# Inverted softmax sums spread over the partitions by a matmul, weights added up and outputs scaled on VectorE

## The diff under test

The inverse is split into a high and a low part, which two DMAs put into rows `k` and `64 + k` of `inv_row` (zero elsewhere). A matmul with `spread` (ones in rows 0 and 1 for the first head's 64 columns, rows 64 and 65 for the second's) sums the parts and puts them on all partitions, in `ps_p`. VectorE multiplies `ot_raw` by it, straight from the bank; it also adds the turned weights up, one step after the exponential. `ot_raw` gets a third buffer, the steps at which TensorE uses `ps_p` move, and a copy in `split_max` becomes a minimum of a tile with itself. GpSimd keeps the triangles.

```diff
-        ot_raw, ot = sb("ot_raw", [P, CH, BANK]), sb("ot", [P, CH, BANK])
+        ot_raw, ot = sb("ot_raw", [P, 1 + 2, BANK]), sb("ot", [P, CH, BANK])
         sum_row, sum_col = sb("sum_row", [P, CH, BANK]), sb("sum_col", [P, CH, BANK // KQ])
-        inv_col, inv_row, inv = (sb("inv_col", [P, CH, BANK // KQ]), sb("inv_row", [P, CH, BANK]),
-                                 sb("inv", [P, CH, BANK]))
+        inv_col, inv_parts = sb("inv_col", [P, CH, BANK // KQ]), sb("inv_parts", [P, CH, 2, BANK // KQ], F32R)
+        inv_row, spread = sb("inv_row", [P, CH, BANK], F32R), sb("spread", [P, P], F32R)
...
-                    by_lane = inv_row[0:P:KQ, ch, :].rearrange("a (i e) -> a i e", i=KQ)
-                    sp.dma_start(by_lane, inv_col[:, ch, :]).then_inc(row_in[ch], 16)
-                    sp.wait_ge(row_in[ch], it * 16 + 16)
-                    for rows in heads:
-                        one = inv_row[rows.start:rows.start + 1, ch, :].unsqueeze(1).to_broadcast([1, KQ, BANK])
-                        sp.dma_start(inv[rows, ch, :], one).then_inc(inv_in[ch], 16)
+                    for k in range(2):
+                        by_lane = f32(inv_row[k:P:KQ, ch, :]).rearrange("a (i e) -> a i e", i=KQ)
+                        sp.dma_start(by_lane, f32(inv_parts[:, ch, k, :])).then_inc(row_in[ch], 16)
...
-                def scale_rows(it, ch):
-                    wait(inv_in[ch], it * 32 + 32)
-                    wait(raw_done, it * CH + ch + 1)
-                    wait(op_full, it * CH + ch + 1 - CH)
-                    nc.gpsimd.tensor_tensor(ot[:, ch, :], ot_raw[:, ch, :], inv[:, ch, :], ALU.mult).then_inc(ot_done, 1)
...
-                        wait(exp_done, it * STEPS + u + 1)
                         if kb >= CT * ch:
+                            wait(exp_done, it * STEPS + u + 1)
                             d = slot[:, :, off:off + P]
                             nc.gpsimd.affine_select(out=d, in_=d, compare_op=ALU.is_ge, fill=0.0, base=0,
                                                     pattern=[[0, 2], [1, P]], channel_multiplier=-1).then_inc(kept, 1)
-                        if kb == 0:
-                            continue
-                        if kb == 1:
-                            if ch == 0:
-                                wait(kept, it * DIAGONALS + 1)
-                                wait(sum_full, it * CH + 1 - CH)
-                                nc.gpsimd.tensor_copy(total[:, :, 0:off], probs_t[:, (u - 1) % RING, :, 0:off])
-                            else:
-                                wait(sum_full, it * CH + 2 - 2 * CH)
-                            before = probs_t[:, (u - 1) % RING]
-                        else:
-                            wait(added, it * ADDS + adds_through(u) - 1)
-                            before = total
-                        if kb >= CT * ch:
-                            wait(kept, it * DIAGONALS + diagonals_through(u))
-                        nc.gpsimd.tensor_tensor(total[:, :, off:BANK], before[:, :, off:BANK], slot[:, :, off:BANK],
-                                                ALU.add).then_inc(added, 1)
...
+                def spread_inverse(it, ch):
+                    wait(row_in[ch], it * 32 + 32)
+                    mm(ps_p[:], spread[:], inv_row[:, ch, :], start=True, stop=True).then_inc(inv_full, 1)
...
+                            spread_inverse(it - 1, 0)
+                        if i == 6 and prv:
                             output(it - 1, (r - 1) % PAIRS, 0)
-                        if i == 6 and closing:
+                        if i == 7 and prv:
+                            if closing:
+                                wait(x_done, b * CH + 1)
                             wait(acc_done, it * CH - 1)
-                            finish(0)
-                        if i == 9 and nxt:
+                            spread_inverse(it - 1, 1)
+                        if i == 8 and prv:
+                            output(it - 1, (r - 1) % PAIRS, 1)
+                        if i == 9 and cur:
                             if prv:
                                 wait(acc_done, it * CH)
-                            elif cur:
-                                wait(row_done, it * CH + 1)
                             else:
-                                wait(qk_ready, 4)
-                            turn_max(it + 1, 0)
+                                wait(qk_ready, it * 4 + 8)
+                            add_lanes(it, par, 0)
...
-                        if i == 8 and prv:
+                        if i == 6 and closing:
+                            wait(acc_done, it * CH - 1)
+                            finish(0)
+                        if i == 9 and nxt:
                             if cur:
                                 wait(row_done, it * CH + 1)
                             else:
-                                wait(x_done, b * CH + 1)
-                            output(it - 1, (r - 1) % PAIRS, 1)
...
-                def raw_out(it, ch):
+                def raw_out(it, par, ch):
                     wait(pv_full, it * STEPS + (CT if ch == 0 else STEPS))
-                    wait(ot_done, it * CH + ch + 1 - CH)
-                    nc.scalar.copy(ot_raw[:, ch, :], ps_o[:]).then_inc(raw_done, 1)
+                    wait(ot_done, it * CH + ch + 1 - CH * (2 - ch))
+                    nc.scalar.copy(ot_raw[:, 2 if ch else par, :], ps_o[:]).then_inc(raw_done, 1)
...
-                    nc.vector.tensor_copy(cols[:, :, :, 0], neg).then_inc(neg_steps, 1)
+                    nc.vector.tensor_tensor(cols[:, :, :, 0], neg, neg, ALU.min).then_inc(neg_steps, 1)
...
-                    wait(row_in[ch], it * 16)
-                    nc.vector.reciprocal(inv_col[:, ch, :], sum_col[:, ch, :]).then_inc(inv_done, 1)
+                    wait(row_in[ch], it * 32)
+                    wait(ot_done, it * CH + ch + 1 - CH)
+                    inv_c = inv_col[:, ch, :]
+                    nc.vector.reciprocal(inv_c, sum_col[:, ch, :]).then_inc(inv_steps, 1)
+                    wait(inv_steps, (it * CH + ch) * 2 + 1)
+                    nc.vector.tensor_tensor(inv_parts[:, ch, 0, :], inv_c, inv_c, ALU.min).then_inc(inv_steps, 1)
+                    wait(inv_steps, (it * CH + ch) * 2 + 2)
+                    nc.vector.tensor_tensor(inv_parts[:, ch, 1, :], inv_c, f32(inv_parts[:, ch, 0, :]), ALU.subtract
+                                            ).then_inc(inv_done, 1)
+                def scale_rows(it, par, ch):
+                    wait(inv_full, it * CH + ch + 1)
+                    wait(raw_done, it * CH + ch + 1)
+                    wait(op_full, it * CH + ch + 1 - CH)
+                    nc.vector.tensor_tensor(ot[:, ch, :], ps_p[:], ot_raw[:, 2 if ch else par, :], ALU.mult
+                                            ).then_inc(ot_done, 1)
...
+                def add_weights(it, par, u):
+                    ch, kb = UNITS[u]
+                    if kb == 0:
+                        return
+                    off = first_query(ch, kb)
+                    slot = probs_t[:, u % RING]
+                    total = sums[:, 0 if ch == 0 else 1 + par]
+                    wait(exp_done, it * STEPS + u + 1)
+                    if ch == 0 or kb >= CT:
+                        wait(kept, it * DIAGONALS + diagonals_through(u))
+                    if kb == 1:
+                        wait(sum_full, it * CH + 1 - CH if ch == 0 else it * CH + 2 - 2 * CH)
+                        if ch == 0:
+                            nc.vector.tensor_copy(total[:, :, 0:off], probs_t[:, (u - 1) % RING, :, 0:off])
+                        before = probs_t[:, (u - 1) % RING]
+                    else:
+                        wait(added, it * ADDS + adds_through(u) - 1)
+                        before = total
+                    nc.vector.tensor_tensor(total[:, :, off:BANK], before[:, :, off:BANK], slot[:, :, off:BANK],
+                                            ALU.add).then_inc(added, 1)
...
+                        if i > 0 and cur:
+                            add_weights(it, par, i - 1)
+                        if i == 0 and prv:
+                            add_weights(it - 1, 1 - par, STEPS - 1)
...
+                            scale_rows(it - 1, 1 - par, 0)
+                        if i == 6 and prv:
                             add_up(it - 1, (r - 1) % PAIRS, 0)
                         if i == 6 and closing:
                             finish(b, 0)
+                        if i == 7 and prv:
+                            scale_rows(it - 1, 1 - par, 1)
...
-                        if i == 10 and cur:
+                        if i == 11 and cur:
...
+            nc.gpsimd.memset(f32(inv_row[:]), 0.0)
+            nc.gpsimd.memset(f32(spread[:]), 0.0)
...
```

(85 more changed lines are left out.)

## The computation

```python
# B=4 batches, S=1024, D=128, 16 heads of 64
h = layernorm(x) * (1 + ca) + sa
q, k, v = h @ w_q, h @ w_k, h @ w_v             # each head
logits = q @ k.T / sqrt(64)                     # causal mask
probs = softmax(logits + mask, axis=keys)
x = x + ga * einsum(probs @ v, w_o)             # summed over the heads
...                                             # router, 32 experts, top 4
```

## Where the time went without the edit

| what | value |
|---|---|
| time, median of 3 runs | 1922.11 us (1920.88 to 1925.57) |
| the profiled execution: time, span | 1925.97 us, 1924.2 us |
| TensorE (PE) busy in the span | 1507.4 us, 78% |
| VectorE (DVE) busy | 972.1 us, 51% |
| ScalarE (ACT) busy | 645.9 us, 34% |
| GpSimd (POOL) busy | 992.8 us, 52% |
| 200 to 1400 us, all attention: PE, DVE, ACT, POOL busy | 1074.2, 572.9, 488.3, 681.5 us |
| granted TensorE clock by 200 us from 200 to 1400 us | 0.95, 0.92, 0.97, 0.93, 0.97, 0.95 |
| DMA of the inverse to 64 partitions, issue to landing | 7.5 us, 128 times |

### One profiled run, no edit

How to read it: one execution, slowest core, us unless ns; L and a number is a source line. 1 busy time by engine, 2 the same in 40 slices (tenths; PEclk the granted TensorE clock), 3 DMA queues, 4 the chain that set the end, 5 groups by cost and what they waited for, 6 DMA issues and landing times. The chain is left out here.

```text
span 1924.2 us, 30741 instructions
## 1 busy us (share of the span) xinstructions
PE 1507.4 (78%) x9197; PEld 868.6 (45%) x9199; DVE 972.1 (51%) x1697; ACT 645.9 (34%) x1058; POOL 992.8 (52%) x949
## 2 busy tenths in 40 slices
PE   2289998999799899979989999899846099989900
PEld 1154444444444444444444444444414087766700
DVE  5244444545344464534446454444325855766763
ACT  2034443444344344434434444344324122111100
POOL 0035556655555664645555566655630077727475
PEclk6579999999899999989989999999966599999955
DMA  3603223232223223222322323232324022646522
GB/s 95 262 1 17 14 13 17 13 15 15 14 13 15 15 13 18 13 14 14 17 13 13 17 13 17 13 15 15 17 12 133 3 67 86 191 139 166 157 74 57
DMA packets 113602, 87.66 MB, mean 46 GB/s; under 512 B 26240, under 2 KB 97440, under 8 KB 113440
## 3 DMA queue, kind: packets, MB, share of 16 engines
q1 hardware_dynamic: 101504, 55.37, 26.3%
q0 software_dynamic: 8192, 16.79, 3.1%
q10 hardware_dynamic: 3744, 13.50, 1.8%
HBM read 32.67 MB, written 35.65 MB: 36 GB/s over the span
## 5 line engine op out<-in xcount | busy, mean ns | idle before, releaser
L790 DVE TENSOR_REDUCE part_max<-ps_mx 128x2 f32<-128x1024 f32 (+3 forms) x384 | 367.8, 958 | 482.6 <-PE ps_mx L467 274.9
L692 ACT ACTIVATE probs_t<-ps_st 128x1024 f32<-128x1024 f32 (+3 forms) x384 | 311.3, 811 | 522.7 <-PE ps_st L447 476.6
L394 POOL TENSOR_TENSOR sums<-sums,probs_t 128x1024 f32<-128x1024 f32 (+3 forms) x256 | 415.7, 1624 | 59.8 <-POOL probs_t L377 36.2
L492 PE MATMUL ps_o<-probs_t,v_two 128*64 128x512 f32 (+3 forms) x1536 | 339.0, 520 | 12.1 <-POOL probs_t L377 12.1
L377 POOL TENSOR_SCALAR_AFFINE_SELECT probs_t<-probs_t 128x256 f32<-128x256 f32 x256 | 107.1, 418 | 260.7 <-ACT probs_t L692 260.6
L358 POOL TENSOR_TENSOR ot<-ot_raw,inv 128x512 f32<-128x512 f32 x64 | 81.2, 1269 | 255.4 <-DMA inv<-inv_row 255.2
L447 PE MATMUL ps_st<-q_hi,k_hi 64*128 64x512 f32 (+2 forms) x768 | 181.5, 469 | 13.2 <-issue 13.2
L1309 POOL DMA_INDIRECT sorted_h<-h,slot x128 | 122.8, 960 | 127.9 <-POOLq L981 89.2
L447 PEld LDWEIGHTS ps_st<-q_hi,k_hi 64*128 64x128 f32 x768 | 74.5, 191 | 235.4 <-issue 174.8
L1319 POOL DMA_INDIRECT fetched<-sorted_y,slot x128 | 123.1, 961 | 90.9 <-issue 38.4
L394 POOL TENSOR_TENSOR sums<-probs_t 128x768 f32<-128x768 f32 x64 | 134.9, 2108 | 67.4 <-ACT probs_t L692 67.3
(11 more groups left out here) (215 smaller groups left out, 2423.0 us busy)
## 6 DMA issues: line engine op xcount, KB each, us to landing
inv<-inv_row SPq DMA_DIRECT2D x128, 128.0 KB, 7.5
sorted_h<-zeros ACTq DMA_DIRECT2D x24, 512.0 KB, 5.5
rows<-sorted_h SPq DMA_DIRECT2D x48, 256.0 KB
sorted_y<-y_rows SPq DMA_DIRECT2D x48, 256.0 KB, 2.2
xs<-in_L_attn_x_BSE SPq DMA_DIRECT2D x4, 512.0 KB, 7.0
raw<-in_L_ffn_gate_w SPq DMA_DIRECT2D x8, 256.0 KB, 3.2
raw<-in_L_ffn_up_w SPq DMA_DIRECT2D x8, 256.0 KB, 3.7
raw<-in_L_ffn_down_w SPq DMA_DIRECT2D x8, 256.0 KB, 4.2
```

The costliest lines, as they stand in the source:

```text
L394: nc.gpsimd.tensor_tensor(total[:, :, off:BANK], before[:, :, off:BANK], slot[:, :, off:BANK], ALU.add).then_inc(added, 1)
L492: last = mm(ps_o[cols, off:BANK], v_two[:, p // 2 % 2, kb, p % 2, cols], probs_t[:, u % RING, hd, off:BANK], start=(kb == 0), stop=(kb == ...
L692: nc.scalar.activation(probs_t[:, u % RING, :, off:BANK], ps_st[:, u % 2, :, off:BANK], ACT.Exp).then_inc(exp_done, 1)
L790: nc.vector.tensor_reduce(part_max[:, :, m], ps_mx[:, :, 0:n], AX.X, ALU.max, negate=True).then_inc(max_done, 1)
```

## Expected

TensorE was taken to bound the kernel; 2.6 + 1.7 + 0.7 - 0.9 - 1.0 = 3.1 us a pass, times 32 passes about 99 us, gave 1825 us, 8 times in 10 between 1780 and 1890.

## On the chip

Faster: a run takes 7.4% less time than it did.

The changed kernel takes 1779.61 us (median of 4 runs, 1777.21 to 1780.26) against 1921.49 us before: ratio 0.9263, 95% interval 0.9239 to 0.9287, 142 us less. That is just under the range forecast (1780 to 1890 us).

What follows compares the result with a forecast made beforehand.

Steps and rivals of the forecast that it cites:

- TensorE bounds the stretch: Between 200 and 1400 us: TensorE bounds the kernel, busy about 90% of the time, some 36.5 of 41 us a pass.
- The wait for the scaled output, 2.6 us a pass, goes: Output projection: TensorE's wait for GpSimd's scaling, 76.1 us in 29 waits, is taken away, saving 2.6 us a pass.
- The clock, 1.7 us a pass: TensorE after that wait: its clock falls and matmuls take longer; put at 1.7 us a pass to be saved.
- The new matmuls, 0.9 us: TensorE: two added 512-column matmuls a pass, 0.4 to 0.5 us each, costing 0.9 us.
- Value matmuls 0.7 us a pass earlier, as GpSimd keeps only the triangles: Value matmuls on TensorE: GpSimd, left with the triangles alone, frees them about 0.7 us a pass earlier.
- TensorE waits 1.0 us a pass more for VectorE, which takes on the adds and the scaling: VectorE, in order, gates the next score maximum with 11 us more work, 30 us a pass: 1 us of new waits allowed.
- The caution: The 1 us a pass allowed for new waits, since VectorE is in order and gates the next score maximum.
- 32 passes, and nothing beside them: Whole kernel: the saving of 3.1 us a pass times 32 passes, about 99 us, with no other term.
- The rival, VectorE as the pace at 2020 us: VectorE's score waits stay beside 30 us of work: pass about 44 us, kernel about 2020 us; chance of slower 0.13.

## Looking back

### Why the direction was right and the size was not

**The main cause of the measured outcome** is that TensorE, which bounds attention, hardly waits any more. Its idle time fell from 4.21 to 0.80 us a pass of 40.66; with its granted clock up from 0.95 to 1.00 of 2.4 GHz its busy time fell by 1.74 us more; the new matmuls cost 0.96. That makes 4.19 us a pass. Two waits had to go together: for the inverse spread by DMA, and, which shows only once that one is gone, for row maxima that VectorE could not split while GpSimd was adding. With the adds put back on GpSimd the changed kernel took 1845.5 us; with only the first add of each pass held back until the maxima were split it took 1772.3 us, though GpSimd added as much as ever. So it is not GpSimd's load that the move of the adds takes away, but a collision: an 8-column VectorE instruction, on which TensorE waits next, took 1247 ns in the median behind GpSimd's add and 157 with the add held back.

Point by point:

- *TensorE bounds the stretch.* Right: it is 97.8% busy after the change.
- *The wait for the scaled output, 2.6 us a pass, goes.* Right: from 200 to 1200 us it was 61.0 us, 2.5 a pass, and no such row is left. Its removal alone would not have been enough: with GpSimd multiplying by ones, so that nothing waited for the DMA and the division was left out, the kernel before took 1867.9 us, 54 us less. A wait for the maxima (29.2 us in 1000) had come, and 18.5 us of the wait for the scaling stayed.
- *The clock, 1.7 us a pass.* Right in size: TensorE's busy time without the new matmuls fell by 1.74 us. The figure was put down without a sum behind it, so that it fits so closely is partly luck.
- *The new matmuls, 0.9 us.* Right: 481 ns each, 0.96 us a pass.
- *Value matmuls 0.7 us a pass earlier, as GpSimd keeps only the triangles.* Too large: TensorE's value matmuls had waited 6.3 us in 1000 for triangles, 0.26 a pass, and this is what went. Nor is it GpSimd's load: with GpSimd adding everything, but at the right moment, that wait is gone too and the kernel is as fast.
- *TensorE waits 1.0 us a pass more for VectorE, which takes on the adds and the scaling.* **This is the step that failed.** No such wait came: TensorE's waits for VectorE fell from 23.2 to 15.7 us in 1000, from 0.94 to 0.57 us a pass. So the term was off by 1.4 us a pass; the waits for GpSimd, 2.7 us a pass in all where the forecast had 3.3, took some of that back, and two stops per 1000 us that no releaser explains gave 0.3. Together TensorE's idle time fell by 3.41 us a pass instead of the 2.3 forecast: 34 us over 31 passes. VectorE does 27.5 us a pass, not 30 (752.64 us in 1000), in the main because the 8-column instructions of the maxima, up to 2.3 us each before, went from 2.9 to 0.8 us a pass. Meanwhile VectorE's waiting for scores fell from 14.8 to 6.4 us a pass: the adds went into that time. The caution was not far off, though: 4.9 us more VectorE work a pass cost 54 us.
- *32 passes, and nothing beside them.* Another 15.5 us came from behind the last pass, where TensorE had waited 5.32 and 7.53 us for the last two scaled outputs. The forecast put this drain, the end of the pipeline, at nothing.
- *The rival, VectorE as the pace at 2020 us.* It did not come, as VectorE's waits did not stay beside its work. But the kernel before with the adds alone moved to VectorE took 2013.9 us, by another road: VectorE, in order, waited for a triangle that GpSimd did only after a scaling that waited for the DMA.

### What to carry to other kernels

Two changes can each be worth little or be harmful and pay only together: moving the adds to VectorE cost 92 us with the DMA awaited and gained 103 us without that wait, so it pays to measure the square before dropping one half. Before moving work to another engine, look for tiny instructions that last many times their usual time on one engine while the other works: holding GpSimd's first add of a pass back (1772.3 us) did what moving 9.5 us of adds a pass did (1779.6 us). And price a new load on an engine against the time that it spends waiting, not only against its busy share, and count the end of the pipeline, where nothing hides a chain.

### What the hardware showed that was not expected

The collision has no row among the waits: the blocked VectorE instruction is booked as busy, 1247 ns in the median instead of 157 for 8 columns in the changed kernel with the adds back on GpSimd, and only TensorE's 28.0 us of waiting in 1000 point to it. GpSimd's add, which had started first, paid nothing: 1.81 us for 768 columns in the mean there, and 1.81 us with the add held back until the VectorE instruction was through. Nor does every collision cost time: in the kernel before another 8-column instruction of the maxima took 2268 ns in the median, and TensorE waited 2.3 us in 1000 for the maxima.
